# First node stage of a four-layer graph network: the rows are centred by GpSimd, the row sums are taken one step further ahead

### What does this kernel compute?

```python
deg = jnp.maximum(segment_sum(ones, dst, num_segments=50000), 1.0)
h = jnp.maximum(_layernorm(x), 0.0)                 # x: 50000 x 64, float32
x = x + _L0_gnn_ref(h, edge_index, W0, b0, prelu_a)
...                                                 # the same for three more layers

def _layernorm(x, eps=1e-05):
    m = mean(x, axis=-1); v = var(x, axis=-1)
    return (x - m) / sqrt(v + eps)

def _L0_gnn_ref(x, edge_index, W, b, prelu_a):
    ...                                             # self loops are appended to the edges
    dinv = rsqrt(deg)
    msg = (x @ W.T)[row] * (dinv[row] * dinv[col])[:, None]
    out = segment_sum(msg, col, num_segments=n) + b
    return where(out >= 0, out, prelu_a * out)
```

### What does the change do?

VectorE's centre stage, for n == 0 alone, now makes the mean (the sum, then a multiplication of 14 values a partition by 1/64) and stops there, at lag 0 in place of lag 1. GpSimd subtracts the mean from the rows into the same buffer. The product of the 14 reciprocals with dinv becomes a scalar_tensor_tensor with the scalar 1.0; this holds for n == 0 and n == 1.

```diff
@@ gpsimd @@
+                def centre(c, slot, turn):
+                    pool.wait_ge(mean_made, c + 1)
+                    if not (isinstance(c, int) and c < NRING):
+                        pool.wait_ge(h_ready, c - NRING + 1)
+                    pool.sem_inc(wait_over, 1)
+                    nc.gpsimd.tensor_tensor(grid(n_q[slot]), grid(n_x[slot]), spread(n_m[slot], CHUNK), ALU.subtract
+                                            ).then_inc(centred, 1)
+
+                if n == 0:
+                    pipeline(pool, CHUNKS, NRING, [(0, centre)], spare=NRING)
@@ vector, centre @@
                     nc.vector.tensor_reduce(n_m[slot], grid(n_x[slot]), axis=AX.X, op=ALU.add).then_inc(x_sum, 1)
                     dve.wait_ge(x_sum, n * CHUNKS + c + 1)
+                    if n == 0:
+                        dve.sem_inc(wait_over_v, 1)
+                        nc.vector.tensor_scalar(n_m[slot], n_m[slot], 1.0 / D, None, ALU.mult).then_inc(mean_made, 1)
+                        return
@@ vector, normalise @@
                     if n < 2:
-                        link(nc.vector.tensor_tensor(n_v[slot], n_v[slot], dinv[n][:, cols(c)], ALU.mult))
+                        link(nc.vector.scalar_tensor_tensor(out=n_v[slot], in0=n_v[slot], scalar=1.0,
+                                                            in1=dinv[n][:, cols(c)], op0=ALU.mult, op1=ALU.mult))
@@ vector, the order of a step @@
                 pipeline(dve, CHUNKS, NRING, {
-                    0: [(3, normalise), (2, variance), (1, centre)],
+                    0: [(3, normalise), (2, variance), (0, centre)],
```

More of the change, by code:

```diff
@@ L345, in gnn_kernel @@
         agg_cleared, wait_over_a = sem("agg_cleared"), sem("wait_over_a")
+        mean_made = sem("mean_made")
         x_part, x_sum, var_sum, norm_step, var_ready = (sem(n) for n in
```

### What does the profiler show before the change?

One profiled execution on the slowest core, in us unless ns is written; L12 is line 12 of the kernel. 1 busy time (PEld: TensorE's weight loads), 2 busy tenths in 40 slices (PEclk: granted clock), 3 DMA queues, 4 the chain that ended last, 5 costly groups with the idle time before them and its releaser, 6 DMA issues.

```text
span 3775.4 us, 97854 instructions
## 1 busy us (share of the span) xinstructions
PE 2442.8 (65%) x29666; PEld 1921.1 (51%) x29666; DVE 2805.8 (74%) x7157; ACT 1425.6 (38%) x4474; POOL 2311.7 (61%) x2254
## 2 busy tenths in 40 slices
PE   5770166666566355555777577878777896555559
PEld 3440055555455245555555466666665554554547
DVE  8988878878799677777788366666654597777776
ACT  6992233333333111110677355555543342111102
POOL 0000166766577777777778677676654597777770
PEclk9995588888765555555899799898887897555559
DMA  6004311111145211111577444444468685111119
GB/s 163 0 0 146 131 23 23 24 23 23 31 157 164 84 26 26 26 26 26 195 262 257 127 100 98 95 102 95 95 80 69 124 279 167 26 26 26 26 25 272
DMA packets 320077, 346.36 MB, mean 92 GB/s; under 512 B 160381, under 2 KB 237328, under 8 KB 319888
## 3 DMA queue, kind: packets, MB, share of 16 engines
q1 hardware_dynamic: 248610, 286.43, 24.3%
q0 software_dynamic: 69120, 58.87, 12.7%
q10 hardware_dynamic: 2286, 0.31, 0.1%
HBM read 208.52 MB, written 149.69 MB: 95 GB/s over the span
## 4 chain that ended last, share of the span: by engine, by line
issue 24%; POOL 22%; DVE 20%; PE 18%; ACT 6%; DMA 5%; DVEq 5%; ACTq 1%; POOLq 0%; SPq 0%
POOL edges_by_src L606 12%; POOL arena L616 8%; DMA arena<-table,arena 4%; DVE arena L1196 3%; ACT arena L700 3%; DVE aggregate L1227 3%; DVEq L1232 3%; PE psum L1563 2%; PE psum L1597 2%; PE psum L1586 2%; DVE arena L1204 2%; PE psum L1579 2%; PE psum L1505 2%; POOL arena L625 2%; DVE arena L1213 2%
## 5 line engine op out<-in xcount | busy, mean ns | idle before, releaser
L616 POOL DMA_INDIRECT arena<-table,arena x1176 | 1133.8, 964 | 868.4 <-ACT arena L795 545.9
L1505 PE MATMUL psum<-arena 128*128 128x64 bf16 x14112 | 772.9, 229 | 529.7 <-DVE arena L1216 529.4
L1505 PEld LDWEIGHTS psum<-arena 128*128 128x128 bf16 x14112 | 687.2, 122 | 636.5 <-issue 521.1
L625 POOL DMA_INDIRECT arena<-table_b,arena x592 | 563.5, 952 | 291.5 <-issue 168.0
L1227 DVE TENSOR_TENSOR aggregate<-aggregate,psum 128x256 f32 x1176 | 491.3, 418 | 80.2 <-PE psum L1505 2.5
L606 POOL DMA_INDIRECT edges_by_src<-meta,position x392 | 452.2, 1153 | 147.8 <-issue 127.2
L1196 DVE TENSOR_SCALAR arena<-col,arena 128x512 bf16<-128x512 f16 x1176 | 378.5, 364 | 141.3 <-issue 95.9
L794 ACT COPY arena<-src_row 128x2 int32 (+1 forms) x588 | 112.0, 190 | 892.8 <-PE psum L1505 876.4
L802 ACT ACTIVATE arena<-psum,minus_big 128x196 bf16<-128x196 f32 x392 | 162.5, 419 | 350.8 <-PE psum L1534 350.8
L1532 PE MATMUL psum<-base_digit,select 98*128 98x196 f16 x784 | 147.5, 289 | 146.3 <-DVE arena L1204 145.7
L1213 DVE TENSOR_TENSOR arena<-arena 128x128 f32<-128x128 f32 x588 | 172.6, 294 | 87.9 <-DMA arena<-table,arena 87.5
(11 more groups left out here) (239 smaller groups left out, 5247.4 us busy)
## 6 DMA issues: line engine op xcount, KB each, us to landing
arena<-x_scratch SPq DMA_DIRECT2D x140, 448.0 KB, 4.1
arena<-table_a SPq DMA_DIRECT2D x592, 96.0 KB
x_scratch<-arena SPq DMA_DIRECT2D x84, 448.0 KB, 2.8
table<-aggregate SPq DMA_DIRECT2D x56, 448.0 KB, 2.5
table<-arena SPq DMA_DIRECT2D x56, 448.0 KB, 2.6
arena<-table,arena POOLq DMA_INDIRECT x1176, 2.5
table_a<-arena SPq DMA_DIRECT2D x28, 672.0 KB, 3.8
table_b<-arena SPq DMA_DIRECT2D x28, 448.0 KB, 4.7
```

Source lines behind the costliest of these rows:

```text
L616: nc.gpsimd.indirect_dma_start(out=e_raw[slot][:, j * D:(j + 1) * D], out_offset=None, in_=table[l][:, :], in_offset=bass.IndirectOffsetOn ...
L625: nc.gpsimd.indirect_dma_start(out=q_b[slot][:, j * D:(j + 1) * D], out_offset=None, in_=table_b[:, :], in_offset=bass.IndirectOffsetOnAxi ...
L1505: last = nc.tensor.matmul(p_win[third[slot]][:, j * WD + b * D:j * WD + (b + 1) * D], e_win[third[slot]][:, j * WP + b * P:j * WP + (b + 1 ...
```

### How fast was the old version?

| | |
|---|---|
| median of 3 runs | 3769.08 us (3768.91 to 3770.7) |
| the profiled execution's own time | 3777.21 us |
| its span in the trace | 3775.4 us |
| VectorE busy | 2805.8 us, 74% of the span |
| TensorE busy (matmul) | 2442.8 us, 65% |
| GpSimd busy | 2311.7 us, 61% |
| ScalarE busy | 1425.6 us, 38% |
| first node stage, first sum of a chunk to last normalise | 304.6 us to 443.6 us |

### What was expected?

VectorE was taken to bound the stage: mean 0.2 + 0.1 + subtraction 1.9 + product 0.3 + normalise 1.0 + variance 1.0 + sum 1.2 = 5.7 us, 0.8 us more, times 28 about 22 us; 3790 us, range 3772 to 3801 us.

### Faster or slower?

About level: a run takes 0.33% more time than it did.

The changed kernel took 3781.39 us (median of 12 runs, 3776.91 to 3786.48) and the kernel before 3769.43 us (12 runs, 3760.28 to 3778.41). The ratio is 1.0033 with a 95% interval of 1.0024 to 1.0042: slower by 12 us.

The account below looks back on a forecast made before the run.

Parts of the forecast that it names:

- Exclusion for a whole instruction: GpSimd copies and VectorE operations with two SBUF inputs exclude each other for a whole instruction: copy 1.77 us, not 0.93; reductions free.
- Both the product and the normalisation would wait: In each step, the product with dinv (0.4 us behind the mean) and normalisation (0.7 us) wait for GpSimd's 1.9 us subtraction.
- The subtraction starts ahead of the product: At the end of a step, GpSimd's subtraction starts some 0.1 us behind the mean, ahead of the product with dinv (0.4 us).
- VectorE bounds the stage: VectorE runs the changed stage without idle time, 4.93 us a chunk; 28 times the period's change is the time's change.
- The sums a step ahead don't help: Sums one step ahead keep ScalarE and the loads off the path, where neither was, so they gain nothing.
- The size: Whole kernel: period 5.7 us, 0.8 us more than before, times 28 about 22 us; 3790 us forecast.
- The way to the other side: GpSimd takes the port after normalise starts, subtraction falls under the reductions: period 4.2 us, 3749 us; chance of faster 0.18.

### Why was the prediction right, and which terms were off?

**The main cause.** The kernel became slower because GpSimd's subtraction, 1.69 us long, reads SBUF and starts just ahead of VectorE's product with dinv, which has two SBUF inputs and is held until the subtraction ends: 1.68 us for 14 values in place of 0.17 us. In the whole stage the held products cost 35.6 us, while taking the centring off VectorE and adding the mean gives back 25.2 us (30.6 less 5.4). That is 10.4 us; the first chunk's normalisation, held as well, adds 1.4 us (2.46 us in place of 1.09). VectorE's busy time in the stage rose by 12.5 us in all (126.2 to 138.6) and its idle time by 1.8 us, which makes the 14.3 us by which the stage ended later. With the mean, and with it the subtraction, put behind the normalisation, so that the subtraction ran under VectorE's reductions, the kernel took 0.9928 times the time before (0.9902 to 0.9954), and the product 0.17 us again. With GpSimd only writing zeros in the same place (the centring left out) the product took 0.17 us, and with GpSimd only copying (centring left out too) it took 0.91 us and ended with the copy, which took 0.94 us.

**Exclusion for a whole instruction, read from the fourth node stage: right.** The prediction took it from the kernel before, where in the fourth node stage a normalisation took 1.82 us beside a GpSimd copy, and the copy 1.77 us in place of 0.93 us. The runs show the same here: the held product ends within 0.03 us of the end of GpSimd's subtraction or copy. The Trainium skill, SBUF — State Buffer, section "SBUF: two separate sides", calls the shared port pair an exclusive lock and counts VectorE operations with two SBUF inputs only against a GpSimd operation that reads SBUF. This case agrees: the product took 0.17 us beside the memset and 0.91 us beside the copy, and a reciprocal with one input, started 0.04 us behind a copy that held the product, kept its 0.24 us.

**Both the product and the normalisation would wait: only one did.** The product waits out the whole subtraction, and the normalisation behind it then finds nothing in its way (1092 ns). The prediction's sum charged the wait only once, so this cost nothing.

**The subtraction starts ahead of the product: right, by a narrow margin.** The subtraction begins 0.43 us behind the mean's start and the product 0.47 us, so in most steps they are 0.02 to 0.04 us apart. The forecast didn't hang on this: in the one step where the product came first, the normalisation was held in its place and lost 1.37 us, nearly as much as the product loses (1.51 us).

**VectorE bounds the stage, and nothing later gives it back: right.** The stage ended 14.3 us later in the trace, the kernel took 12 us more, with an interval of 9 to 16 us.

**The sums a step ahead don't help: right within 2.4 us.** With the sums alone put back one step, the period stayed 5.52 us and the stage ended 2.4 us later, which was lost in the last steps, where the pipeline empties, and not in the period.

**The form of the product: of no effect.** With the tensor_tensor put back alone the kernel took 1.0032 times the time before (1.0015 to 1.0048), the changed one 1.0033.

**The size: too large.** The prediction said 21 us more, 3790 us; measured were 12 us more, 3781.39 us, inside its range of 3772 to 3801 us. Its period, the time of one chunk, was 5.7 us, and 5.51 us was measured. The term that was off most is the subtraction: estimated as twice a copy's time, 1.9 us, measured 1.69 us. The start of the subtraction behind the mean's start was put at 0.3 us and is 0.43 us; from its end to the normalisation 0.3 us were allowed and 0.18 us are needed. Then the difference of the periods, 0.8 us, was multiplied by all 28 chunks. The steady difference is 0.58 us (5.51 less 4.93), and it acts on 23 steps, which makes 13.3 us. The two ends of the stage add about 1 us to that: the second step of the start took 1.9 us more than before (6.81 and 4.94 us, with the held normalisation in it), while the last three steps took 5.36, 2.94 and 2.94 us in place of 4.71, 4.71 and 2.94 us, 1.1 us less, because the sums are a step ahead and two steps have no subtraction beside them.

**The way to the other side didn't come about.** The prediction gave 18% to a faster kernel, above all for the case that the subtraction starts too late to hold the normalisation. In the first chunk this can be seen: the product began 0.01 us ahead of the subtraction and got through, but the normalisation begins only 0.2 us later and took the wait. For the gain the subtraction would have to come behind the start of the normalisation as well. From the timeline of the changed kernel:

```profile
311.87 0.17 DVE L1172 SCALAR_TENSOR_TENSOR arena<-arena,dinv 128x14 f32<-128x14 f32 x1
311.88 1.72 POOL L605 TENSOR_TENSOR arena<-arena 128x896 f32<-128x896 f32 x1 [2.18 <-DVE arena L1145]
312.08 2.46 DVE L1174 SCALAR_TENSOR_TENSOR aggregate<-arena 128x896 f32<-128x896 f32 x1
```

### What carries over to other kernels?

In this kernel, work moved from VectorE to GpSimd was free while VectorE did something that GpSimd's subtraction didn't hold: reductions, which kept their 1.08 us beside it. So look at which VectorE operation comes right after the semaphore that releases GpSimd; if it has two SBUF inputs, put the release behind the last of these, which here turned 12 us lost into some 27 us won (0.9928 of 3770; in the traces the stage ended 28 us earlier than before). An operation in the profile that takes ten times its usual time for the same shape (here 1.68 us in place of 0.17 us), and ends with another engine's operation, is probably held by it, and it counts as busy.

### What did the runs show that was not expected?

An operation with a single SBUF input can be held as well. In the changed kernel's start-up the multiplication that makes the mean, 14 values and one input, met the subtraction of the chunk before, and took 0.69 us in place of 0.17 us; a reduction that ran at the same time wasn't touched. From its timeline:

```profile
305.90 1.08 DVE L1141 TENSOR_REDUCE arena<-arena 128x14 f32<-128x896 f32 x1
306.11 1.69 POOL L605 TENSOR_TENSOR arena<-arena 128x896 f32<-128x896 f32 x1 [304.42 <-DVE arena L1145]
307.14 0.69 DVE L1145 TENSOR_SCALAR arena<-arena 128x14 f32<-128x14 f32 x1
```

307.14 + 0.69 is 307.83, and 306.11 + 1.69 is 307.80. The prediction counted only operations with two inputs. One input alone doesn't decide it: the reciprocal, with one input too, wasn't held beside a copy (0.24 us). The Trainium skill, in the same section of SBUF — State Buffer, names VectorE operations in a 2-port mode too; whether this multiplication ran in such a mode no run here shows. It took half a microsecond longer, once.

GpSimd's subtraction with two inputs took 1.69 us, 1.8 times a copy of the same 896 values (0.94 us) and 2.0 times a memset (0.84 us); none of the three was longer where a reduction ran beside it, for the copy and the memset in the stage's start alone (0.93 and 0.84 us).
